# A decoder layer's first pass: B and C broadcast by DMA, C products on GpSimd, half of the B products through ScalarE and TensorE

**Trace summary.** The page is one execution under the profiler, slowest core; times in us unless marked ns, Lnnn a source line. Parts: engine busy times, 40 slices in busy tenths (PEclk is TensorE's granted clock), DMA queues, the critical chain, the costliest instruction groups (busy, mean ns, idle before and its releaser), DMA issues. The chain is left out here.

```text
span 8068.2 us, 94556 instructions
## 1 busy us (share of the span) xinstructions
PE 6962.1 (86%) x22800; PEld 3559.8 (44%) x22800; DVE 6062.1 (75%) x15040; ACT 3713.0 (46%) x6396; POOL 4650.4 (58%) x3995
## 2 busy tenths in 40 slices
PE   4788988889888888888888888887559999999997
PEld 2234434444344434344344443433435555565564
DVE  4588889888998889988888888997325555555554
ACT  1555656556665566656665556664211111111111
POOL 0587778877888777887778777887001111111111
PEclk5899999999999999999989999998779999999998
DMA  0000000000000000000000000000440000110000
GB/s 28 16 17 17 23 17 18 27 20 23 17 18 29 17 23 17 18 29 17 23 17 18 29 17 23 17 15 29 163 138 30 29 29 29 34 34 29 29 29 18
DMA packets 174909, 236.69 MB, mean 29 GB/s; under 512 B 16669, under 2 KB 120231, under 8 KB 172715
## 3 DMA queue, kind: packets, MB, share of 16 engines
q1 hardware_dynamic: 157354, 214.27, 8.5%
q10 hardware_dynamic: 17024, 16.78, 0.6%
HBM read 150.26 MB, written 80.74 MB: 29 GB/s over the span
## 5 line engine op out<-in xcount | busy, mean ns | idle before, releaser
L1195 POOL TENSOR_TENSOR arena<-arena 128x512 f32<-128x512 f32 x2048 | 2573.0, 1273 | 924.3 <-PE psum L801 673.9
L1105 DVE TENSOR_TENSOR_SCAN arena<-psum,arena 128x512 f32<-128x512 f32 x2048 | 2454.3, 1215 | 487.6 <-ACT psum L967 444.0
L801 PE MATMUL psum<-arena 128*128 128x512 f32 x4096 | 2201.1, 636 | 72.6 <-POOL arena L1181 69.3
L967 ACT ACTIVATE psum<-arena 128x508 f32<-128x508 f32 x2048 | 1400.3, 688 | 807.6 <-DVE arena L1105 800.4
L1181 POOL TENSOR_TENSOR arena<-arena 128x512 f32<-128x512 f32 x1024 | 1363.3, 1331 | 31.1 <-DVE arena L1105 30.8
L801 PEld LDWEIGHTS psum<-arena 128*128 128x128 f32 x4096 | 809.5, 204 | 857.8 <-issue 581.5
L783 PE MATMUL psum<-arena 96*128 96x512 bf16 x1792 | 667.1, 395 | 207.9 <-ACT arena L947 159.0
L1785 POOL TENSOR_SCALAR arena<-arena 128x4 f32<-128x4 f32 x160 | 36.7, 229 | 1263.3 <-DVE arena L1651 1263.2
L1097 DVE TENSOR_TENSOR arena<-arena,psum 128x512 f32<-128x512 f32 x1024 | 680.7, 665 | 25.3 <-PE psum L783 25.0
L947 ACT COPY arena<-psum 128x512 f32<-128x512 f32 x512 | 294.3, 588 | 548.6 <-PE psum L783 547.7
L671 PE MATMUL psum<-arena 128*128 128x512 f32 x1024 | 490.4, 608 | 30.6 <-ACT arena L990 27.5
(11 more groups left out here) (216 smaller groups left out, 10404.2 us busy)
## 6 DMA issues: line engine op xcount, KB each, us to landing
arena<-in_xT_dram SPq DMA_DIRECT2D x32, 512.0 KB
arena<-in_x_dram SPq DMA_DIRECT2D x32, 512.0 KB, 3.8
x_scratch<-arena SPq DMA_DIRECT2D x32, 512.0 KB, 4.8
xin_scratch<-arena SPq DMA_DIRECT2D x64, 256.0 KB, 4.5
arena<-kernel_scratch SPq DMA_DIRECT2D x32, 512.0 KB, 4.2
arena<-y_scratch SPq DMA_DIRECT2D x32, 512.0 KB
arena<-x_scratch SPq DMA_DIRECT2D x32, 512.0 KB, 3.7
out_dram<-arena SPq DMA_DIRECT2D x32, 512.0 KB
```

What stands on the lines that cost most here:

```text
L801: pe.matmul(y_ps, ident, ring[:, u % RING], start=False, stop=n == NS - 1).then_inc(S["nsum"], 1)
L967: act.activation(seqs(decay_ps[:, u % 2])[:, :, 1:L], seqs(dt[par][:, c])[:, :, 1:L], ACT.Exp, scale=negA[:, c, n:n + 1]).then_inc(S["deca ...
L1105: dve.tensor_tensor_scan(s, decay_ps[:, u % 2], s, 0.0, ALU.mult, ALU.add).then_inc(S["scan"], 1)
L1195: pool.tensor_tensor(ring[:, u % RING], uu[par][:, c], Bb[:, n], ALU.mult).then_inc(S["bx"], 1)
```

**Old kernel.**

| what | before |
|---|---|
| time, median of 3 runs | 8055.24 us (8050.85 to 8067.73) |
| profiled execution, its time and its span | 8069.98 us, 8068.2 us |
| busy over the whole span: PE, DVE, ACT, POOL | 86%, 75%, 46%, 58% |
| GpSimd products `u*B` (L1195, x2048) | 1273 ns each |
| 512 KB load of x into the arena, issue to landing | 3.8 us |
| DMA over the span | 236.69 MB, mean 29 GB/s |

**Task.**

```python
xt = conv1d(xc) + conv_b ; xs = silu(xt)
dt, Bm, Cm = split(xs @ x_proj_w.T, [64, 80])      # Bm, Cm: 16 states each
dt = softplus(dt @ dt_proj_w.T + dt_proj_b)
deltaA  = exp(dt[..., None] * A)                   # 512 channels x 16 states
deltaBx = dt[..., None] * Bm[:, :, None, :] * xs[..., None]
def step(h, inputs):
    dA, dBx, c = inputs
    h = dA * h + dBx
    return h, einsum("bdn,bn->bd", h, c)
y = (scan(step) + D * xs) * silu(z)
out = y @ out_proj_w.T
```

**Change tried.** C is no longer spread by TensorE. The x projection's B and C rows are stored to a DRAM scratch and loaded back with a broadcast to all partitions: eight B rows once per block, and all sixteen C rows once per chunk, two at a time into four buffers. All C products are on GpSimd. The B products of even units stay on GpSimd; for odd units ScalarE scales a transposed `u` (time on partitions) by B as a per-partition scalar, four 128x128 instructions, and TensorE turns it back into a PSUM bank which the scan reads. Each second decay is in SBUF, so there are four decay buffers. The order of the side steps is set anew.

```diff
-POOL_NS = (1, 3, 5, 7, 9, 11, 13, 15)
-GATE_AT = 5
+ACT_AHEAD = 3
+PE_AHEAD = 1
+PAIRS = 4
+BC_AT = 15
+GATE_AT = 4
+def through_pe(u):
+    return u % 2 == 1
+def state(u):
+    n = u % NS
+    return n // 2 + (NS // 2 if through_pe(u) else 0)
...
+            def load_c(i, v):
+                j, w = before(i, v * 2, PAIRS * 2)
+                need(sp, "hc", j, w + 2)
+                sp.dma_start(Cb[:, v % PAIRS], bc_d[None, NS + v % 8:2 * NS:NS // 2, bass.ts(i, T)]
+                             .to_broadcast([P, 2, T])).then_inc(S[f"ld_C{v % PAIRS}"], 16)
...
+            def spread_bx(i, u):
+                v = u // 2
+                need(pe, "bxt", i, v + 1)
+                j, w = before(i, u, 4)
+                need(pe, "scan", j, w + 1)
+                for b in range(G):
+                    mm = pe.transpose(bx_ps[:, v % 2, b * L:(b + 1) * L], bxt[:, v % 2, b * P:(b + 1) * P], ident)
+                mm.then_inc(S["bxp"], 1)
...
-            def copy_b(n, i):
-                act.copy(Bb[:, n], spread[:, SPREAD_BANK["b", n]]).then_inc(S["bb_sb"], 1)
+            def scale_bx(i, par, u):
+                c, v = u // NS, u // 2
+                need(act, "bt", i, 1)
+                need(act, "ut", i, c + 1)
+                need(act, "bxp", i, v - 1)
+                for b in range(G):
+                    a = act.activation(bxt[:, v % 2, b * P:(b + 1) * P], uT(par, c)[:, b * P:(b + 1) * P], ACT.Identity,
+                                       scale=BT[par][:, b, state(u):state(u) + 1])
+                a.then_inc(S["bxt"], 1)
...
                     s = ring[:, u % RING]
-                    dve.tensor_tensor_scan(s, decay_ps[:, u % 2], s, 0.0, ALU.mult, ALU.add).then_inc(S["scan"], 1)
-                    if u and not on_pool(u - 1):
-                        times_c(i, u - 1)
+                    if through_pe(u):
+                        need(dve, "bxp", i, u // 2 + 1)
+                        j, w = before(i, u, RING)
+                        need(dve, "nsum", j, w + 1)
+                        dve.tensor_tensor_scan(s, decay_sb[:, u // 2 % 2], bx_ps[:, u // 2 % 2], 0.0, ALU.mult, ALU.add)\
+                            .then_inc(S["scan"], 1)
+                    else:
+                        need(dve, "bx", i, u // 2 + 1)
+                        dve.tensor_tensor_scan(s, decay_ps[:, u // 2 % 2], s, 0.0, ALU.mult, ALU.add)\
+                            .then_inc(S["scan"], 1)
...
-                if on_pool(u):
-                    pool.tensor_tensor(h, h, Cb[:, k], ALU.mult).then_inc(S["hcp"], 1)
+                need(pool, "scan", i, u + 1)
+                need(pool, f"ld_C{u // 2 % PAIRS}", i, 16 * (u // 2 // PAIRS + 1))
+                h = ring[:, u % RING]
+                pool.tensor_tensor(h, h, Cb[:, u // 2 % PAIRS, u % 2], ALU.mult).then_inc(S["hc"], 1)
```

More of the change, by code:

```diff
@@ L68 @@
     in_mm=8, xp_mm=1, dt_mm=4, conv0=4, tap=8, conv=4, zc=4, xs=1, zs=1,
-    dtr=1, bc_hi=1, bc_r1=1, bc_mid=1, bc_cp=1, bcp=1,
+    bc=1, st_bc=16, ld_B0=16, ld_B1=16, ld_B2=16, ld_B3=16,
+    ld_C0=128, ld_C1=128, ld_C2=128, ld_C3=128, bt_mm=1, bt=1, ut_mm=4, ut=4,
     vabs=4, vrelu=4, vexp=1, w1=1, rest=1, vln=1, ds_mm=4, dt=4, u=4,
-    bb_mm=16, bb_sb=16, cc_mm=len(POOL_NS), cc_sb=len(POOL_NS), cb_mm=C * (NS - len(POOL_NS)),
-    decay=64, bx=64, scan=64, hcd=C * (NS - len(POOL_NS)), hcp=C * len(POOL_NS), nsum=64, y=4, yg=4,
+    decay=64, bx=32, bxt=32, bxp=32, scan=64, hc=64, nsum=64, y=4, yg=4,
     o_mm=2, res=2, st1=4, mv1=1, ve1=1, rs1=1, nm1=1, nb1=1, x1=4, st2=4, mv2=1, ve2=1, rs2=1, tmb=1,
@@ L84 @@
         + ["xa", "film0", "film1", "film2", "film3"])
[L85 to L94, removed]
+PE_AT = dict(xc0=2, xc1=3, xc2=6, xc3=7, op0=8, op1=8, op2=9, op3=10, z0=13, z1=13, z2=14, x1T=17, z3=19, qk=21,
+             sc0=22, xp=24, bt=26, dt0=29, sc1=29, dt1=30, dt2=34, at0=35, dt3=36, sc2=36, at1=40, ds0=42, ds1=43,
+             ds2=44, sc3=45, at2=49, ds3=51, tu0=53, at3=53, xa=54, tu1=55, film0=56, film1=58, tu2=59, film2=60,
+             tu3=60, film3=62)
+ACT_AT = dict(xc0=5, y3=5, xc1=5, xc2=6, xc3=9, z0=12, x1=14, z1=14, z2=15, x1T=16, z3=19, qk=23, si=24, xp=26,
+              sm0=26, bt=28, dt0=31, dg0=31, dt1=33, dt2=34, sm1=36, dt3=38, at0=39, se=39, dg1=39, sl=40, at1=42,
+              sm2=44, ds0=44, ds1=46, dg2=46, ds2=48, at2=49, sm3=50, ds3=52, dg3=52, at3=53, tu0=53, xa=54, tu1=56,
+              tu2=62, tu3=63)
+DVE_AT = dict(xc0=4, xc1=4, xc2=5, xc3=6, ln1=12, ln2=18, tka0=24, tkb0=24, tkc0=24, tkd0=26, sm0=26, tka1=31,
+              tkb1=32, tkc1=33, tkd1=34, sm1=35, tka2=38, sr=38, tkb2=39, tkc2=40, tkd2=41, sm2=42, tka3=46, tkb3=47,
+              tkc3=48, tkd3=49, sm3=49, film0=57, film1=59, film2=62, film3=63)
+POOL_AT = dict(mask=4, y3=6, rs1=15, rs2=21, sp0=45, sp1=48, sp2=53, sp3=59)
 def steps_at(table, u, which):
@@ L131, in bank_before, with halves_before @@
     return None
[L134 to L176, removed]
+def through_pe(u):
[3 more added lines that the diff above has]
+    return n // 2 + (NS // 2 if through_pe(u) else 0)
+def halves_before(u):
+    return u // 2
 class Carve:
@@ L509, in pass1 @@
         uu = [cv.f32(C * T).rearrange("p (c t) -> p c t", c=C) for _ in range(2)]
[L510 to L515, removed]
+        dtr_bc = cv.f32(T)
+        dtr, bc = dtr_bc[0:R], dtr_bc[R:R + 2 * NS]
+        BT = [cv.f32(G * 2 * NS).rearrange("p (b n) -> p b n", b=G) for _ in range(2)]
+        Bb = cv.f32(NS // 2 * T).rearrange("p (n t) -> p n t", n=NS // 2)
+        Cb = cv.f32(PAIRS * 2 * T).rearrange("p (s k t) -> p s k t", s=PAIRS, k=2)
+        bxt = cv.f32(2 * T).rearrange("p (s t) -> p s t", s=2)
+        decay_sb = cv.f32(2 * T).rearrange("p (s t) -> p s t", s=2)
+        uT5 = cv.f32((C + 1) * T).rearrange("p (c t) -> p c t", c=C + 1)
         ring = cv.f32(RING * T).rearrange("p (s t) -> p s t", s=RING)
@@ L533, in pass1, with uT, before @@
         nmax, esum, rinv, rq = cv.f32(H), cv.f32(H), cv.f32(H), cv.f32(H)
-        decay_ps, spread, score, y_ps, side = psum[:, 0:2], psum[:, 2:4], psum[:, 4], psum[:, 5], psum[:, 6:8]
+        decay_ps, bx_ps, score, y_ps, side = psum[:, 0:2], psum[:, 2:4], psum[:, 4], psum[:, 5], psum[:, 6:8]
         score_h = score.rearrange("p (h g) -> p h g", h=H)
+        def uT(par, c):
+            return uT5[:, c if c < C - 1 else C - 1 + par]
+        def before(i, u, back):
+            return (i, u - back) if u >= back else (i - 1, C * NS + u - back)
         def tile_ps(name):
@@ L609, in store_xin, with store_bc, load_b, iteration @@
                     sp.dma_start(xin_d[h][:, bass.ts(i, G), :], xn[:, :, h * P:(h + 1) * P]).then_inc(S["st_xin"], 16)
[L611 to L621, removed]
+            def store_bc(i):
+                need(sp, "bc", i, 1)
+                sp.dma_start(bc_d[:, bass.ts(i, T)], bc).then_inc(S["st_bc"], 16)
+            def load_b(i, k):
+                if k == 0:
+                    need_apart(sp, ("st_bc", i, 16), ("bx", i - 1, 26))
+                else:
+                    need(sp, "bx", i - 1, 24 + 2 * k + 2)
+                sp.dma_start(Bb[:, 2 * k:2 * k + 2], bc_d[None, 2 * k:2 * k + 2, bass.ts(i, T)]
+                             .to_broadcast([P, 2, T])).then_inc(S[f"ld_B{k}"], 16)
+            def load_c(i, v):
[3 more added lines that the diff above has]
+                             .to_broadcast([P, 2, T])).then_inc(S[f"ld_C{v % PAIRS}"], 16)
+            def iteration(i, ahead, front, back, older):
+                for v in range(C * NS // 2):
+                    load_c(i, v)
+                    if v == 1 and older:
+                        store_rest(i - 2)
+                        store_xin(i - 2)
+                    if v == 2:
+                        if back:
+                            load_back(i - 1)
+                        load_b(i, 3)
+                    if v == 10 and back:
+                        store_x1(i - 1)
+                    if v == 12 and ahead:
+                        need(sp, "in_mm", i + 1, 8)
+                        load_xT(i + 2)
+                    if v == BC_AT and front:
+                        store_bc(i + 1)
+                    if v in (27, 29, 31) and front:
+                        load_b(i + 1, (v - 27) // 2)
             load_xT(0)
@@ L625, in _ @@
             load_xT(1)
-            iteration(0, NB > 2, False)
+            store_bc(0)
+            for k in range(3):
+                load_b(0, k)
+            iteration(0, NB > 2, True, False, False)
             if NB > 2:
-                iteration(1, True, True)
+                iteration(1, True, True, True, False)
                 if NB > 4:
                     with sp.Fori(2, NB - 2, 1) as i:
-                        iteration(i, True, True)
-                iteration(NB - 2, False, True)
-            iteration(NB - 1, False, True)
+                        iteration(i, True, True, True, True)
+                iteration(NB - 2, False, True, True, True)
```

(147 more changed lines are left out.)

25 lines of the change are left out of this document (8 added, 17 removed).

**Effect.** Change in run time: -2.8%.

The changed kernel took 7833.23 us (median of 4, 7825.18 to 7838.58) against 8056.45 us for the kernel before: ratio 0.9718, 95% interval 0.9705 to 0.9731, so 223 us faster. Forecast were 7620 us. The sign and the range hold, the size is about half.

The account below looks back on a forecast made before the run. VectorE, TensorE and ScalarE come close together, none relieved below 127 us; TensorE's 146 us plus in-order waits gives 154 us per block. Saving 13.5 us times 32 blocks, 430 us, led to 7620 us, range 7350 to 7880.

Parts of the forecast that it names:

- a block settles near 154 us: First pass: a four-sequence block falls from about 167.5 us to near 154, a little above TensorE's 146; 430 us over 32 blocks.
- whether the C loads arrive in time: C broadcasts, 32 loads of 512 KB per block: one must land every 4.8 us, against 3.8 us per load before.
- TensorE stays near 146 us: First pass, per block: TensorE loses 56 spreads (21 us) and gains 144 transposes (19 us), from 148 us busy.
- four decay buffers take away most of the 13 us of waits for decays: First pass: scans wait 13 us per block, nearly all for ScalarE's decays; four buffers instead of two remove most.
- 21 us of C products leave VectorE: First pass: 32 C products of 665 ns per block leave VectorE, 21 us, which leaves it 127 us.
- The way to a slower kernel, loads or ScalarE making a block 172 us,: ScalarE's 131 us plus waits, or non-overlapping loads, make a block 172 us, about 8200 us in all; chance of slower 0.14.

**Why the direction and the range held, and the size did not.**

- **The main cause.** The change is worth about 480 us and gives 256 of them back to one new wait. The changed kernel takes 7833 us, 223 below the 8056 of before. With GpSimd's reading of the attention mask put at unit 12 of the 64 in a block (four sequences), in place of unit 4, and nothing else altered, it takes 7577 us. In the kernel before, that mask's load was issued 5.3 us before GpSimd came to the step, and landed in 3.9 us. The change put it behind C loads and stores in SyncE's stream: it was now issued 0.8 us after GpSimd had come to the step, and landed in 6.5 us. GpSimd stood 7.4 us per block in front of the step, and TensorE, which sums GpSimd's products in order, stood with it. Block: 167.5 us before, 160.5 after, 152.3 with the step moved.
- **That a block settles near 154 us: the term that failed.** The forecast summed work per engine and added some 8 us of waits. The work was right within 6 us: TensorE 149.1 us per block (forecast 146), GpSimd 133.7 (136), VectorE 128.3 (127), ScalarE 125.0 (131). The waits were not. It asked whether the C loads arrive in time, and they did: no product waited for one. It put nothing for the other loads, which now stand behind C loads, and so missed the mask's: 8.2 us per block, more than the whole miss of 6.5. The measured time lies 47 us inside the slow end of the range (7880 us), with a wait that was not in the sum.
- **That TensorE stays near 146 us: right within 3 us, and not the whole bound.** Its idle time fell from 19.3 to 11.5 and, without the mask wait, 5.9 us per block. But with the mask step moved and three quarters of the new transposes left out the time was only 54 us lower; with ScalarE's four scalings made one, 112 us lower. Neither engine sets the block alone.
- **That four decay buffers take away most of the 13 us of waits for decays: wrong in size, and partly right in kind.** VectorE still waited 10.2 us per block for decays (before: 12.3). Yet the depth seems to be needed now: with decays held to two units ahead (the mask step moved, and one more side step) the kernel took 8020 us, with three 7603, with four 7577. With two ahead ScalarE, 125 us busy, waits 23 us per block for scans. In the old arrangement, without VectorE's C products, a third decay bank in PSUM brought only 44 us.
- **That 21 us of C products leave VectorE: right, but worth little alone.** Leaving them out of the kernel before brought 131 us, 3 us per block; the waits for decays rose to 20.8 us. A likely reason, read from the waits, is the other thing that the change removes. In the kernel before, TensorE spread rows of B and C through two PSUM banks, which came free by ScalarE's copies (all B rows, odd C rows) or VectorE's products (even C rows). ScalarE waited 308.8 us in 17.91 blocks, 17 us per block, in front of the B copies for a spread, and the decays queued behind. One spread bank in place of two, with fewer spreads, cost 115 us, but at a lower granted clock (0.93 against 0.95), so this is support and no proof.
- **What stays open.** How the 350 us beyond the 131 divide between the spreads' leaving, the deeper decays and the new order of the side steps was not isolated by a run. In the old kernel a third decay buffer in SBUF made it 303 us slower; there a scan with both inputs in SBUF took 1704 ns and not 1212, some 10 us per block for the 21 such scans.
- **The way to a slower kernel, loads or ScalarE making a block 172 us,** did not come: a block took 160.5 us. ScalarE is no clear limit either. Taking 16.5 us of its work per block away brought 3.3 us; taking 7.8 us from TensorE brought 2.1.

**What to carry to other kernels.**

When a change adds many transfers to a queue, follow every transfer that was on that queue before: list when each is issued now, how many us before its use, and which in-order engine meets its data first. The mask's load had only 1.4 us to spare before the change. A stall of 7.4 us per block at one step of an engine with slack (GpSimd, busy 133.7 of 160.5 us) was paid in full here, because TensorE takes its results in order. And where engines are coupled by small rings, price relief together with run-ahead: 21 us per block taken from VectorE in the old arrangement came to 3.

**What the chip showed that was not expected.**

A scan whose two inputs both lie in SBUF, beside a busy GpSimd, took 1704 ns in the mean (1217 to 2375 over the stretch, median 1776), against 1212 with the decay in PSUM; GpSimd's products then took 1416 and 1494 ns in place of 1273 and 1336. In the change the odd scans read their decay from SBUF but the product from PSUM, and stay at 1209 ns. The Trainium skill, in "SBUF — State Buffer", section "Who interferes with whom", says that a VectorE instruction with two SBUF inputs contends with a GpSimd instruction that reads SBUF; these rows agree, though no run varied GpSimd's load. So the detour of half the B products through PSUM has a second use: the decays of the odd units can lie in SBUF without this slowdown.
